# Attention and feed-forward on 8 cores: the first two silus moved behind the softmax, gate and up products of tiles 4 to 6 in front of the first down products

## The chip, the cores and the metric

One Trainium2 chip, 8 of its cores, each running the same program on its own 256 rows of the output. The metric is the device time of the slowest core in microseconds (us), lower is better. Engines are called PE (TensorE), DVE (VectorE), ACT (ScalarE), POOL (GpSimd) and SP (SyncE).

## The reference

The input x has 2048 rows of 512. `xn` is its layer norm. Two branches read `xn`:

```python
qkv = xn @ Wqkv + bqkv                      # q, k, v of width 128
attn = softmax(q @ k.T / sqrt(128))         # one head, 2048 x 2048
s = (attn @ v) @ Wo + bo
gate = silu(xn @ Wg.T);  up = xn @ Wu.T     # 1792 inner columns
g = silu((gate * up) @ Wd.T)
out = x + s * g
```

`Wg`, `Wu` and `Wd` are int4 values times a float scale for every group of 128 inputs (or of 128 inner columns for `Wd`). So a product is made for each group of 128 and scaled per output when it is added up.

## The kernel before, in words

**Tiles.** The 1792 inner columns are 14 tiles of 128. A tile's gate and its up are made of 4 groups each, `("g", tile, at)` and `("u", tile, at)` with `at` 0 to 3. A tile's down product is 4 items `("y", tile, j)`, one for each 128 of the 512 outputs. Each item is 2 matmuls of 128x256 (the high and the low half of a number split into two f16 values), and two items make a *pair*, which fills one PSUM bank. `FFN_ITEMS` is the written-out order of all 168 items, 84 pairs. PE works through it in order. A pair's bank is free again when both items are drained.

**Draining.** `drained_by_vector` says who takes an item out of PSUM. ACT (`drain`, L532) writes the first group of a tile (`at` 0) as scale times product into `g32`/`u32`, and the down items into a ring `y_part`. DVE (`accumulate`, L773) adds later groups onto `g32`/`u32`. For tiles 0, 1, 2, 4 and 5 (`POOL_ADDS`) the last group is written by ACT into a part of `y_part` and added by POOL (`add_gate_up`, L400). POOL also adds each tile's down items to `ysum` (`add_y`, L386).

**From gate and up to down.** For tiles 2u and 2u+1 together: `silu(u)` on ACT (L547), `make_h(u)` on DVE (L787, silu times up), `h_hi(u)` on ACT (L553, the high half as f16), `h_lo(u)` on POOL (L392, the rest). Only then can PE make the items `y` of these two tiles.

**Attention.** Keys are taken in 8 rounds `kp` of 256. PE makes `scores(kp)` (L1201) and adds minus the maximum to them (`subtract_maximum`, L1210). ACT makes the exponential twice (L609 as f16, L611 as f32), DVE writes their difference (`p_lo`, L910), and PE multiplies with the values (`weighted_values`, called PV here, L1225), 4 rounds behind. The result is divided by its sum on DVE (`normalise_o`, L924 and L927), turned on PE (`transpose_o`, L1237), split on ACT and DVE (`o_hi` L625, `split_o` L933) and multiplied with Wo on PE (`attention_out`, L1246).

**Order.** All queues are written out by hand. Each engine runs its own list in order and stops at the first wait that isn't met. The items are made at these places: pairs 0 to 9 between the projections, pairs 10 to 15 in score rounds 0 to 2, pairs 16 to 18 in rounds 5 to 7 (`early_product(EARLY + kp - 5)`), pair 19 after PV(4), pairs 20 to 22 between the last PVs, and from 23 on one after another. From pair 25 on, PE waits for pair n-5 to be drained. Pairs 16 to 19 in front of that use banks 7 and 5 in turn, so pair 19 waits until pair 17 is drained. `transpose_o` stands behind pair 28 and `attention_out` behind pair 33.

**In the kernel before** pairs 16 to 19 are the down items of tiles 0 and 1, all drained by ACT. They need `h_lo(0)`, and so `silu(0)` and `h_hi(0)` stand in ACT's list ahead of the first exponential. The exponential and silu lie in different function tables of ACT, and a load of a table stands ahead of each change.

Of the kernel before, what the change touches and what calls it, by code (L numbers as in the profile page):

```python
# [31 lines left out]
HT = HID // P  # L32
# [40 lines left out]
WARM = 80  # L73


def ffn_items():

    def gate_up(u):
        return [(kind, 2 * u + b, g) for b in range(2) for g in range(HT) for kind in "gu"]

    def down(tile):
        return [("y", tile, j) for j in range(HT)]

    steps = []
    for u in range(PAIRS):
        gu = gate_up(u)
        if u == 0:
            steps.append(gu)
        elif u == 1:
            steps.append(gu + down(0) + down(1))  # L90
        elif u == 2:
            steps.append(gu)
        else:

            ys = down(2 * u - 4) + down(2 * u - 3)
            if u < PAIRS - 1:
                steps.append([item for n in range(HT) for item in gu[4 * n:4 * n + 4] + ys[2 * n:2 * n + 2]])
            else:
# [9 lines left out]
FFN_ITEMS = [item for step in FFN_STEPS for item in step]  # L108

APART_Y = (9, 10, 11, 12)  # L110
FIRST_Y = 4
EARLY = FIRST_Y * HT
POOL_ADDS = (0, 1, 2, 4, 5)
AHEAD = EARLY + HT
MAIN = 2


def drained_by_vector(item):

    kind, tile, at = item  # L120
    if kind == "y":
        return tile == OT - 1 or (tile in APART_Y and at < 2)
    return 0 < at < (HT - 1 if tile in POOL_ADDS else HT)


# [15 lines left out]
def build(nc, x, xT, wqkv, wo, columns, gate_q, up_q, down_q, outT):  # L141
    with ExitStack() as ctx:
# [167 lines left out]
        def _(pool):  # L310
# [84 lines left out]
            def add_gate_up(tile):  # L395

                for n, (kind, dst) in enumerate((("g", g32), ("u", u32))):
                    pool.wait_ge(*drained((kind, tile, HT - 1)))
                    pool.wait_ge(*drained((kind, tile, HT - 2)))
                    nc.gpsimd.tensor_tensor(dst[:, tile // 2 % G_RING, tile % 2, :],  # L400
                                            dst[:, tile // 2 % G_RING, tile % 2, :],
                                            y_part[:, tile % Y_RING, n, :], ALU.add
                                            ).then_inc(s["gu_added"], 1)

            normalise_group(0)
# [19 lines left out]
            split_k(4)  # L425
            add_gate_up(1)
            add_gate_up(2)
            for kp in range(KP):

                if kp == 2:  # L430
                    h_lo(0)


            add_y(0)
            add_y(1)
            for u in range(MAIN, len(FFN_STEPS)):
                if u == MAIN:
                    add_gate_up(FIRST_Y)
                if u < PAIRS:
                    h_lo(u - 1)  # L440
                if u == MAIN:
                    add_gate_up(FIRST_Y + 1)
                for tile in (2 * u - 4, 2 * u - 3):
                    if u > MAIN and not drained_by_vector(("y", tile, HT - 1)):
                        add_y(tile)

            pool.wait_ge(s["residual_landed"], 16)
# [10 lines left out]
        def _(act):  # L458
# [53 lines left out]
            def drain(item):  # L512
                kind, tile, at = item
                act.wait_ge(*produced(item))
                if kind == "y":
                    if tile >= Y_RING:
                        act.wait_ge(s["y_added"], tile - Y_RING + 1)
                    if tile in POOL_ADDS:
                        act.wait_ge(s["gu_added"], both_added(tile))
                    dst, scale = y_part[:, tile % Y_RING, at, :], down_dq[:, at, tile:tile + 1]  # L520
                elif added_by_pool(item):
                    if tile >= Y_RING:
                        act.wait_ge(s["y_added"], tile - Y_RING + 1)
                    dst, scale = ((y_part[:, tile % Y_RING, 0, :], gate_dq) if kind == "g" else
                                  (y_part[:, tile % Y_RING, 1, :], up_dq))
                    scale = scale[:, tile, at:at + 1]
                else:
                    if tile // 2 >= G_RING:
                        act.wait_ge(s["h_ready"], tile // 2 - G_RING + 1)
                    dst = (g32 if kind == "g" else u32)[:, tile // 2 % G_RING, tile % 2, :]  # L530
                    scale = (gate_dq if kind == "g" else up_dq)[:, tile, at:at + 1]
                nc.scalar.activation(dst, ffn_out(item), ACT.Copy, scale=scale  # L532
                                     ).then_inc(s["act_drained"], 1)

            def silu(u):
# [4 lines left out]
                    act.wait_ge(s["gu_added"], both_added(2 * u + 1))  # L540
                else:
                    act.wait_ge(*drained(("g", 2 * u + 1, HT - 1)))
                if u:
                    act.wait_ge(s["h_ready"], u)
                if u == 1:
                    act.wait_ge(*drained(early(AHEAD - 1)[1]))
# [32 lines left out]
            for c in range(2, NG):  # L579
# [12 lines left out]
                store_v(c - 1)  # L592
                store_k_hi(c)
            store_k32(NG - 1)
            drain_early(7)
            drain_early(8)
            silu(0)
            nc.scalar.activation(act_warm[:], ident[:, 0:1], ACT.Exp)
            store_v(NG - 1)
            drain_early(11)  # L600
            h_hi(0)
            drain_early(12)


            for kp in range(KP):
                act.wait_ge(s["score_product"], kp + 1)
                if kp >= P_RING:
# [2 lines left out]
                                     ).then_inc(s["p_hi_ready"], 1)  # L610
                nc.scalar.activation(scores_of(kp), scores_of(kp), ACT.Exp, scale=exp_scale[:, 0:1]  # L611
                                     ).then_inc(s["exp_done"], 1)
                if kp >= KP - 3:
                    drain_early(EARLY + kp - (KP - 3))
                if kp == 5:
                    act.wait_ge(s["wo_fit_ready"], 1)
                    nc.scalar.activation(wo16[:, 0, :], wo32[:], ACT.Copy, scale=fit[:, 3:4]
                                         ).then_inc(s["wo_hi_ready"], 1)

            drain_early(AHEAD - 1)  # L620

            def o_hi():

# [26 lines left out]

            for u in range(MAIN, len(FFN_STEPS)):
                for n, item in enumerate(i for i in FFN_STEPS[u] if not drained_by_vector(i)):
                    if n == 2 and u < PAIRS:
                        silu(u - 1)
                    if n == 6 and u < PAIRS:
                        h_hi(u - 1)
                    if n == 8 and u == u_last:
                        last_silu(0)
                    if n == 2 and u == u_last + 1:
                        last_h_hi(1)  # L660
                    drain(item)
                if u == MAIN:
                    o_hi()
                if u == u_last:
                    last_h_hi(0)
                    store_attention(0)
# [17 lines left out]
        def _(dve):  # L684
# [64 lines left out]
            def accumulate(item):  # L749
# [17 lines left out]
                        else:  # L767
                            dve.wait_ge(s["y_added"], tile)
                else:
                    dve.wait_ge(*drained((kind, tile, at - 1)))  # L770
                    dst = (g32 if kind == "g" else u32)[:, tile // 2 % G_RING, tile % 2, :]
                    scale = (gate_dq if kind == "g" else up_dq)[:, tile, at:at + 1]
                nc.vector.scalar_tensor_tensor(dst, ffn_out(item), scale, dst, ALU.mult, ALU.add  # L773
                                               ).then_inc(s["dve_drained"], 1)

# [124 lines left out]

            accumulate_early(9)
            accumulate_early(10)
            make_h(0)
            split_v(4)
            for kp in range(KP):
                if kp < 3:
# [9 lines left out]
                if kp == 3:  # L916
                    fit_wo()
                if kp == 6:
                    wo_lo()

            def normalise_o():
                sums = o_ps[:, 0:QT * (D + 1)].rearrange("p (q e) -> p q e", e=D + 1)
# [67 lines left out]
        def _(pe):  # L990
# [99 lines left out]
            def ffn_product(item):  # L1090
# [3 lines left out]
                if n % 2 == 0:  # L1094
# [4 lines left out]
                        pe.wait_ge(s["up_landed"], 16)  # L1099
                    elif pair == 1:  # L1100
                        pe.wait_ge(s["q32_ready"], 1)
                    elif pair == EARLY + 1:
                        pe.wait_ge(s["max_reduced"], QT * NG)
                        pe.wait_ge(s["wo_fit_ready"], 1)
                    elif pair < AHEAD:
                        wait_for_pair(pair - 2)
                    elif pair < AHEAD + F_RING:
                        if pair == AHEAD:
                            pe.wait_ge(s["gate_rest_landed"], 16)
                            pe.wait_ge(s["up_rest_landed"], 16)  # L1110
# [214 lines left out]
```

## Time and profile before

| | |
|---|---|
| median of 3 runs | 123.04 us (122.69 to 123.39) |
| the profiled execution's own time | 122.56 us |
| its span on the slowest core (core 0), first to last instruction | 120.8 us |
| spans of the 8 cores | 118.7 to 120.8 us |
| busy: PE, DVE, ACT, POOL | 96.8, 88.2, 81.7, 72.4 us |
| mean granted TensorE clock, core 0 | 0.971 |

The span is the time from the first to the last instruction on one core, and the 1.8 us that the execution's time is longer lie around it. All rows are of core 0. A row of the timeline gives the start, the duration, engine, line, operation, output and inputs, and in brackets how long the engine was idle before and on whom it waited. Durations of neighbours overlap by about 0.1 us, since an instruction starts while the one before it still empties its pipeline. So the distance between starts is what an instruction costs in a queue.

### The profile page before, as it was taken

How to read it: one execution, taken by the hardware profiler on the slowest of the kernel's cores; microseconds unless marked ns; L12 is line 12 of the kernel's file. 1: busy time of each engine (PE TensorE's matmuls, PEld its weight loads, DVE VectorE, ACT ScalarE, POOL GpSimd, SP SyncE). 2: the span in 40 equal slices, each digit the busy share in tenths (PEclk: the TensorE clock that was granted, in tenths of full speed). 3: DMA queues.
4: the chain of work that ended last, by engine and by line, in shares of the span. 5: the costliest groups of instructions: out<-in, count | busy, mean ns of one | idle time of the engine just before them, and what ended most of it. 6: DMA issues, size and time to landing. Idle time of an engine off the chain costs nothing.

```text
span 120.8 us, 2774 instructions; the slowest of 8 cores (118.7 to 120.8 us)
## 1 busy us (share of the span) xinstructions
PE 96.8 (80%) x964; PEld 79.6 (66%) x964; DVE 88.2 (73%) x221; ACT 81.7 (68%) x170; POOL 72.4 (60%) x82
## 2 busy tenths in 40 slices
PE   6940957497899999999969699996999999986400
PEld 6930955376569679678848598984987777664200
DVE  0036795799798955959847944469889998999890
ACT  3002332839737757546999779998889898969650
POOL 7006469869937806117062001988199999999982
PEclk9998599999999999999999999999999999999995
DMA  1999999999999999996000000000000000000005
GB/s 43 168 290 275 332 311 207 228 237 204 162 179 163 163 173 188 159 166 133 13 0 0 5 0 0 5 0 3 0 0 0 5 3 0 0 0 0 5 3 174
DMA packets 6318, 12.07 MB, mean 100 GB/s; under 512 B 288, under 2 KB 2976, under 8 KB 6176
## 3 DMA queue, kind: packets, MB, share of 16 engines
q0 software_dynamic: 2256, 5.51, 28.9%
q1 hardware_dynamic: 3088, 5.24, 15.4%
q10 hardware_dynamic: 960, 1.14, 3.7%
q8 instruction: 8, 0.13, 0.4%
q14 instruction: 6, 0.05, 0.2%
HBM read 16.87 MB, written 0.52 MB: 144 GB/s over the span
## 4 chain that ended last, share of the span: by engine, by line
PE 36%; ACT 17%; DVE 16%; POOL 11%; issue 11%; DMA 6%; POOLq 1%; DVEq 0%; ACTq 0%
PE bank L1128 15%; PE bank L1036 7%; DMA x_rows<-x 6%; PE bank L1000 5%; PE bank L1063 4%; ACT y_part L532 3%; DVE u L773 3%; DVE bn L697 3%; POOL x_rows L327 3%; DVE xnT L722 2%; POOL x_mul L364 2%; ACT L547 2%; ACT p L609 2%; ACT bank L611 2%; DVE g L773 2%
## 5 line engine op out<-in xcount | busy, mean ns | idle before, releaser
L386 POOL TENSOR_TENSOR ysum<-ysum,y_part 128x1024 f32<-128x1024 f32 (+1 forms) x13 | 27.0, 2079 | 12.2 <-ACT y_part L532 11.2
L773 DVE SCALAR_TENSOR_TENSOR g<-bank,gate_dq,g 128x256 f32<-128x256 f32 x37 | 17.7, 478 | 7.8 <-PE bank L1128 4.6
L1128 PE MATMUL bank<-xnT,gate 128*128 128x256 f16 x112 | 21.3, 272 | 2.0 <-DVE u L773 0.8
L1128 PE MATMUL bank<-xnT,up 128*128 128x256 f16 x112 | 21.4, 272 | 0.0
L532 ACT ACTIVATE y_part<-bank,down_dq 128x256 f32<-128x256 f32 x44 | 18.1, 489 | 2.4 <-PE bank L1128 2.4
L773 DVE SCALAR_TENSOR_TENSOR u<-bank,up_dq,u 128x256 f32<-128x256 f32 x37 | 17.5, 474 | 0.0
L1128 PE MATMUL bank<-h,down 128*128 128x256 f16 x112 | 16.0, 272 | 1.6 <-DVE ysum_apart L757 0.5
L697 DVE BATCH_NORM_STATS2 bn<-x_rows 128x6 f32<-128x512 f32 x16 | 10.1, 680 | 8.0 <-DMA x_rows<-x 8.0
L1000 PE MATMUL bank<-ident,x_rows 128*128 128x128 f32 x64 | 9.6, 295 | 6.8 <-POOL x_rows L327 6.7
L1036 PE MATMUL bank<-xnT,wqkv 128*128 128x256 f16 (+1 forms) x72 | 12.7, 326 | 2.6 <-POOL wqkv L342 1.7
L1128 PEld LDWEIGHTS bank<-xnT,gate 128*128 128x128 f16 x112 | 9.7, 97 | 5.8 <-DVE u L773 2.2
L1128 PEld LDWEIGHTS bank<-h,down 128*128 128x128 f16 x112 | 10.4, 97 | 4.6 <-DVE u L773 1.6
L722 DVE TENSOR_TENSOR xnT<-bank,xnT 128x512 f16<-128x512 f32 x16 | 10.4, 684 | 3.8 <-ACT xnT L465 3.8
L1000 PEld LDWEIGHTS bank<-ident,x_rows 128*128 128x128 f32 x64 | 7.8, 151 | 8.0 <-issue 4.7
L364 POOL TENSOR_TENSOR x_mul<-var_eps,minus_half 128x4 f32<-128x4 f32 (+1 forms) x5 | 4.5, 899 | 13.1 <-DVE minus_mean L712 13.1
L1063 PE MATMUL bank<-wqkv,xnT 128*128 128x128 f16 x192 | 12.2, 219 | 0.0
L1063 PEld LDWEIGHTS bank<-wqkv,xnT 128*128 128x128 f16 x192 | 11.4, 98 | 0.6 <-POOL wqkv L342 0.3
L1128 PEld LDWEIGHTS bank<-xnT,up 128*128 128x128 f16 x112 | 10.9, 97 | 1.3
L1036 PEld LDWEIGHTS bank<-xnT,wqkv 128*128 128x128 f16 x72 | 6.7, 98 | 7.4 <-POOL wqkv L342 2.0
L465 ACT ACTIVATE xnT<-bank 128x512 f16<-128x512 f32 x16 | 9.0, 594 | 3.7 <-PE bank L1000 3.7
L508 ACT ACTIVATE x_rows<-x_rows,x_add,x_mul 128x512 f32<-128x512 f32 x5 | 4.1, 811 | 9.7 <-POOL x_add L367 9.7
L354 POOL TENSOR_TENSOR k<-k 128x512 f16<-128x512 f32 (+1 forms) x5 | 4.8, 965 | 9.6 <-ACT k L497 9.6
(125 smaller groups left out, 196.7 us busy)
## 6 DMA issues: line engine op xcount, KB each, us to landing
x_rows<-x SPq DMA_DIRECT2D x3, 1024.0 KB, 18.5
down<-down_q POOLq DMA_DIRECT2D x1, 1792.0 KB, 39.4
gate<-gate_q POOLq DMA_DIRECT2D x1, 1280.0 KB, 22.8
up<-up_q POOLq DMA_DIRECT2D x1, 1280.0 KB, 29.9
x_rows<-x SPq DMA_DIRECT2D x2, 512.0 KB, 9.2
wqkv<-wqkv ACTq DMA_DIRECT2D x1, 768.0 KB, 10.0
x_res<-xT SPq DMA_DIRECT2D x1, 512.0 KB, 26.6
gate<-gate_q POOLq DMA_DIRECT2D x1, 512.0 KB, 13.1
```

Of the source, the lines that this page charges most:

```text
L354: nc.gpsimd.tensor_tensor(k16[:, 1, rows_of(c)], k32[:, c % 2, 0:width(c)], k16[:, 0, rows_of(c)], ALU.subtract).then_inc(s["k_lo_ready"], 1)
L364: nc.gpsimd.tensor_tensor(x_mul[:, tiles], var_eps[:, tiles], minus_half[:, tiles], ALU.pow).then_inc(s["mul_ready"], 1)
L386: nc.gpsimd.tensor_tensor(ysum[:, js[0]:], ysum[:, js[0]:], y_part[:, tile % Y_RING, js[0]:], ALU.add).then_inc(s["y_added"], 1)
L465: nc.scalar.activation(xnT[:, 0, :, t * P:(t + 1) * P], xT_ps(t), ACT.Copy).then_inc(s["xn_hi_ready"], 1)
L532: nc.scalar.activation(dst, ffn_out(item), ACT.Copy, scale=scale).then_inc(s["act_drained"], 1)
L697: done = nc.vector.bn_stats(bn6[:, t, :], x_rows[:, t, :])
L722: nc.vector.tensor_tensor(xnT[:, 1, :, t * P:(t + 1) * P], xT_ps(t), xnT[:, 0, :, t * P:(t + 1) * P], ALU.subtract).then_inc(s["xn_lo_read ...
L773: nc.vector.scalar_tensor_tensor(dst, ffn_out(item), scale, dst, ALU.mult, ALU.add).then_inc(s["dve_drained"], 1)
L1000: last = nc.tensor.transpose(bank[xT_at(t)][:, i * P:(i + 1) * P], x_rows[:, t, i * P:(i + 1) * P], ident[:])
L1036: last = nc.tensor.matmul(out, wqkv16[:, w, i, w0:w0 + D], xnT[:, a, i, rows], start=(i == 0 and (w, a) == (0, 0)), stop=(i == HT - 1 and ...
L1063: last = nc.tensor.matmul(v_ps[:, n * D:(n + 1) * D], xnT[:, a, i, t * P:(t + 1) * P], wqkv16[:, w, i, 2 * D:3 * D], start=(i == 0 and (a, ...
L1128: last = nc.tensor.matmul(ffn_out(item), w, moving, start=(part == 0), stop=(part == 1))
```

## The change

It takes `silu(0)` and `h_hi(0)` out of ACT's list ahead of the exponentials, and the one-column exponential `act_warm`, which brings the table load, goes up to right behind `store_k32(NG - 1)`. `make_h(0)` leaves DVE's list there too. The pairs 16 to 19 become gate and up of tile 4, the pairs 20 to 27 gate and up of tiles 5 and 6, and the down items of tiles 0 and 1 become pairs 28 to 31. Tile 7 and the down items of tiles 2 and 3 are pairs 32 to 39. From pair 40 on the order is unchanged. Pairs 17 and 18 are drained by DVE, behind `p_lo(6)` and `p_lo(7)`. The first group of tile 5 is drained by DVE also, as a plain scaling. `silu(0)`, `silu(1)` and `h_hi(0)` come on ACT behind the last exponential. `transpose_o` goes behind pair 31, `attention_out` behind pair 36, `o_hi` ahead of the last four down items of tile 1, and `split_o` behind the first two vector items of step 3.

```diff
 def ffn_items():
-            steps.append(gu + down(0) + down(1))
+            steps.append(gu + gate_up(FIRST_Y))
         elif u == 2:
-            steps.append(gu)
+            steps.append(gate_up(FIRST_Y + 1, FIRST_Y + 2) + down(0) + down(1))
+        elif u == 3:
+            gu = gate_up(FIRST_Y + 3)
+            steps.append(gu[:4] + down(2) + gu[4:] + down(3))
...
+PARTS_AT = {0: 0, 1: 1, 2: 2, 4: 3, 5: 2}
...
 def drained_by_vector(item):
+    if tile == FIRST_Y + 1 and at == 0:
+        return True
...
 # POOL
-            for kp in range(KP):
-                if kp == 2:
-                    h_lo(0)
+            h_lo(0)
+            add_gate_up(FIRST_Y)
+            h_lo(1)
+            add_gate_up(FIRST_Y + 1)
             add_y(0)
             add_y(1)
-            for u in range(MAIN, len(FFN_STEPS)):
-                if u == MAIN:
-                    add_gate_up(FIRST_Y)
+            for u in range(MAIN + 1, len(FFN_STEPS)):
                 if u < PAIRS:
                     h_lo(u - 1)
-                if u == MAIN:
-                    add_gate_up(FIRST_Y + 1)
...
 # ACT: drain and silu
-                    if tile in POOL_ADDS:
-                        act.wait_ge(s["gu_added"], both_added(tile))
+                    for added in POOL_ADDS:
+                        if PARTS_AT[added] == tile:
+                            act.wait_ge(s["gu_added"], both_added(added))
...
-                if u:
+                if u > 1:
                     act.wait_ge(s["h_ready"], u)
...
 # ACT: its list
             store_k32(NG - 1)
+            nc.scalar.activation(act_warm[:], ident[:, 0:1], ACT.Exp)
             drain_early(7)
             drain_early(8)
-            silu(0)
-            nc.scalar.activation(act_warm[:], ident[:, 0:1], ACT.Exp)
             store_v(NG - 1)
             drain_early(11)
-            h_hi(0)
             drain_early(12)
...
-                if kp >= KP - 3:
-                    drain_early(EARLY + kp - (KP - 3))
                 if kp == 5:
+                    drain_early(EARLY)
...
+            silu(0)
             drain_early(AHEAD - 1)
+            silu(1)
+            h_hi(0)
...
-                    if n == 2 and u < PAIRS:
+                    if n == 2 and MAIN < u < PAIRS:
                         silu(u - 1)
-                    if n == 6 and u < PAIRS:
+                    if n == (2 if u == MAIN else 6) and u < PAIRS:
                         h_hi(u - 1)
+                    if u == MAIN and n == 8:
+                        o_hi()
...
-                if u == MAIN:
-                    o_hi()
...
 # DVE
             accumulate_early(10)
-            make_h(0)
             split_v(4)
...
                 if kp == 6:
+                    accumulate_early(EARLY + 1)
                     wo_lo()
+                if kp == 7:
+                    accumulate_early(EARLY + 2)
...
-                    if u == MAIN and n == 5:
+                    if u == MAIN and n == 2:
+                        make_h(0)
+                    if u == MAIN and n == 6:
                         normalise_o()
                     if n == (4 if u == MAIN else 3) and u < PAIRS:
                         make_h(u - 1)
-                    if u == MAIN + 1 and n == 0:
+                    if u == MAIN + 1 and n == 2:
                         split_o()
...
 # PE
+                    elif pair == EARLY:
+                        pe.wait_ge(s["gate_rest_landed"], 16)
+                        pe.wait_ge(s["up_rest_landed"], 16)
+                        wait_for_pair(pair - 2)
...
-                if n == 2 * AHEAD + 17:
+                if n == 2 * AHEAD + 23:
                     transpose_o()
-                if n == 2 * AHEAD + 27:
+                if n == 2 * AHEAD + 33:
                     attention_out()
```

## Rows read from the trace of the kernel before

**Rows 1.** Busy time by stretch: PE, PEld, DVE, ACT, POOL; then granted clock, DMA share, GB/s.
```profile
57.00:67.60 10.60, 8.37 (x76) 6.82 (x74) 7.92 (x19) 10.49 (x18) 2.53 (x3) 1.00 0.02 5
67.60:78.90 11.30, 11.29 (x148) 10.55 (x149) 6.01 (x16) 9.65 (x21) 3.67 (x2) 1.00 0.01 3
78.90:89.30 10.40, 9.39 (x86) 7.85 (x83) 8.43 (x22) 9.35 (x22) 7.01 (x8) 1.00 0.00 1
```
**Rows 2.** Timeline, ACT ahead of and at the first exponential.
```profile
55.02 0.47 ACT L532 ACTIVATE y_part<-bank,gate_dq 128x256 f32<-128x256 f32 x1 [1.20 <-PE bank L1128]
...
57.07 1.28 ACT L547 ACT_TABLE_LOAD   x1 [0.34 <-POOL u L400]
...
59.01 1.28 ACT L598 ACT_TABLE_LOAD   x1
...
60.42 0.67 ACT L503 ACTIVATE v<-bank,qkv_unscale 128x512 f16<-128x512 f32 x1
...
62.57 0.49 ACT L532 ACTIVATE u<-bank,up_dq 128x256 f32<-128x256 f32 x1
...
62.93 0.71 ACT L609 ACTIVATE p<-bank,exp_scale 128x512 f16<-128x512 f32 x1
```
**Rows 3.** Timeline, PE: last v products, pair 12, PV(0).
```profile
55.69 1.50 PE L1063 MATMUL bank<-wqkv,xnT 128*128 128x128 f16 x24
...
60.31 0.38 PE L1128 MATMUL bank<-xnT,gate 128*128 128x256 f16 x2
...
67.59 0.84 PE L1225 MATMUL bank<-v,p 128*128 128x129 f16 x12 [1.08 <-DVE u L773]
```
**Rows 4.** Chain that ended last: one pair, one PV round on PE.
```profile
69.31 0.44 PE bank L1128 x4
69.75 0.70 PE bank L1225 x12
```
**Rows 5.** Timeline, DVE: four accumulating drains in a row.
```profile
111.30 1.65 DVE L773 SCALAR_TENSOR_TENSOR ysum_apart<-bank,down_dq,ysum_apart 128x256 f32<-128x256 f32 x4
```
**Rows 6.** Timeline, ACT, PE and DVE at the end of the softmax.
```profile
73.00 0.70 ACT L609 ACTIVATE p<-bank,exp_scale 128x512 f16<-128x512 f32 x1
...
73.57 1.53 PE L1225 MATMUL bank<-v,p 128*128 128x129 f16 x24
...
74.36 0.69 DVE L910 TENSOR_TENSOR p<-bank,p 128x512 f16<-128x512 f32 x1 [1.80 <-ACT bank L611]
...
74.97 0.74 DVE L898 SCALAR_TENSOR_TENSOR wo<-wo,fit 128x512 f16<-128x512 f32 x1
...
75.11 0.60 PE L1128 MATMUL bank<-h,down 128*128 128x256 f16 x4
```
**Rows 7.** Timeline, all engines: from the turned attention to step 4's first group.
```profile
82.75 0.44 PE L1237 MATMUL bank<-ident,o_norm 128*128 128x128 f32 x2 [0.98 <-DVE o_norm L927]
...
83.22 0.47 ACT L625 ACTIVATE o<-bank,bqkv_sc 128x256 f16<-128x256 f32 x1 [0.23 <-PE bank L1237]
...
83.78 0.48 DVE L933 SCALAR_TENSOR_TENSOR o<-bank,bqkv_sc,o 128x256 f16<-128x256 f32 x1
...
85.39 1.47 PE L1246 MATMUL bank<-o,wo 128*128 128x256 f16 x12
...
89.53 0.84 ACT L532 ACTIVATE y_part<-bank,down_dq 128x256 f32<-128x256 f32 x2 [0.34 <-PE bank L1128]
...
90.83 0.48 DVE L773 SCALAR_TENSOR_TENSOR g<-bank,gate_dq,g 128x256 f32<-128x256 f32 x1 [0.20 <-PE bank L1128]
```
**Rows 8.** Timeline, POOL, DVE and PE: what paces the steps behind.
```profile
87.80 1.16 POOL L392 TENSOR_TENSOR h<-h 128x512 f16<-128x512 f32 x1 [2.76 <-ACT h L553]
88.92 4.86 POOL L386 TENSOR_TENSOR ysum<-ysum,y_part 128x1024 f32<-128x1024 f32 x2
...
93.39 0.47 DVE L773 SCALAR_TENSOR_TENSOR u<-bank,up_dq,u 128x256 f32<-128x256 f32 x1
...
94.01 0.38 PE L1128 MATMUL bank<-xnT,gate 128*128 128x256 f16 x2 [0.23 <-DVE u L773]
```

More of the change, by code:

```diff
@@ L73, with gate_up @@
 WARM = 80
+FIRST_Y = 4
 def ffn_items():
-    def gate_up(u):
-        return [(kind, 2 * u + b, g) for b in range(2) for g in range(HT) for kind in "gu"]
+    def gate_up(*tiles):
+        return [(kind, tile, g) for tile in tiles for g in range(HT) for kind in "gu"]
     def down(tile):
@@ L85, in ffn_items @@
     for u in range(PAIRS):
-        gu = gate_up(u)
+        gu = gate_up(2 * u, 2 * u + 1)
         if u == 0:
@@ L110 @@
 APART_Y = (9, 10, 11, 12)
-FIRST_Y = 4
 EARLY = FIRST_Y * HT
 POOL_ADDS = (0, 1, 2, 4, 5)
+PARTS_AT = {0: 0, 1: 1, 2: 2, 4: 3, 5: 2}
 AHEAD = EARLY + HT
@@ L401, in add_gate_up @@
                                             dst[:, tile // 2 % G_RING, tile % 2, :],
-                                            y_part[:, tile % Y_RING, n, :], ALU.add
+                                            y_part[:, PARTS_AT[tile], n, :], ALU.add
                                             ).then_inc(s["gu_added"], 1)
@@ L427, in _ @@
             add_gate_up(2)
-            for kp in range(KP):
-                if kp == 2:
-                    h_lo(0)
+            h_lo(0)
+            add_gate_up(FIRST_Y)
+            h_lo(1)
+            add_gate_up(FIRST_Y + 1)
             add_y(0)
             add_y(1)
-            for u in range(MAIN, len(FFN_STEPS)):
-                if u == MAIN:
-                    add_gate_up(FIRST_Y)
+            for u in range(MAIN + 1, len(FFN_STEPS)):
                 if u < PAIRS:
                     h_lo(u - 1)
-                if u == MAIN:
-                    add_gate_up(FIRST_Y + 1)
                 for tile in (2 * u - 4, 2 * u - 3):
-                    if u > MAIN and not drained_by_vector(("y", tile, HT - 1)):
+                    if not drained_by_vector(("y", tile, HT - 1)):
                         add_y(tile)
@@ L517, in drain @@
                         act.wait_ge(s["y_added"], tile - Y_RING + 1)
-                    if tile in POOL_ADDS:
-                        act.wait_ge(s["gu_added"], both_added(tile))
+                    for added in POOL_ADDS:
+                        if PARTS_AT[added] == tile:
+                            act.wait_ge(s["gu_added"], both_added(added))
                     dst, scale = y_part[:, tile % Y_RING, at, :], down_dq[:, at, tile:tile + 1]
                 elif added_by_pool(item):
[L522 to L525, printed above, removed]
+                    if tile == FIRST_Y + 1:
+                        act.wait_ge(s["gu_added"], both_added(2))
+                    dst, scale = ((y_part[:, PARTS_AT[tile], 0, :], gate_dq) if kind == "g" else
+                                  (y_part[:, PARTS_AT[tile], 1, :], up_dq))
                     scale = scale[:, tile, at:at + 1]
@@ L769, in accumulate @@
                 else:
-                    dve.wait_ge(*drained((kind, tile, at - 1)))
+                    if at:
+                        dve.wait_ge(*drained((kind, tile, at - 1)))
                     dst = (g32 if kind == "g" else u32)[:, tile // 2 % G_RING, tile % 2, :]
                     scale = (gate_dq if kind == "g" else up_dq)[:, tile, at:at + 1]
+                    if at == 0:
+                        nc.vector.tensor_scalar(dst, ffn_out(item), scale, None, ALU.mult
+                                                ).then_inc(s["dve_drained"], 1)
+                        return
                 nc.vector.scalar_tensor_tensor(dst, ffn_out(item), scale, dst, ALU.mult, ALU.add
@@ L1107, in ffn_product @@
                     elif pair < AHEAD + F_RING:
-                        if pair == AHEAD:
-                            pe.wait_ge(s["gate_rest_landed"], 16)
-                            pe.wait_ge(s["up_rest_landed"], 16)
                         pe.wait_ge(s["p_lo_ready"], KP - S_RING + 1 + pair - AHEAD)
```

## The prediction

> **What bounds the kernel now.** I read the busy time by stretch first, then the chain of waits, then the timeline of every engine from 53 to 96 us, and laid the changed order over it. Three stretches matter, each with another bound [rows 1]. From 57.0 to 67.6 us ACT is busy for 10.49 of 10.60 us and PE for 8.37. From 67.6 to 78.9 PE is busy for 11.29 of 11.30. From 78.9 to 89.3 PE is busy for 9.39 of 10.40. Behind that a loop runs through all engines: the last down pair of a step is drained by ACT, then ACT drains the next tile's first group, DVE adds the following groups (90.83, [rows 7]), and PE waits for DVE at 94.01 [rows 8].
>
> Costs in a queue are distances between starts. A pair on PE costs 0.44 us and a PV round 0.70 [rows 4]. A drain on ACT costs 0.36 (62.57 to 62.93, [rows 2]). On DVE four drains take 1.65 us; with 0.48 for the last alone that is 0.39 each [rows 5, 7], 0.78 a pair.
>
> **Part 1: ACT ahead of the softmax, -1.27 us.** Removed there: the silu load (57.07, 1.28 us), silu(0), and h_hi(0). Moved: the exp load of 1.28 us, which goes behind store_k32. ACT has 1.20 us of idle there, up to 55.02 [rows 2], so the load and the small exponential push two drains by about 0.15 us, which nobody waits for: they are done at 56.6 in any case. If that cover were gone, the price would be the load's 1.28 us. Then PE sets the pace. The v products end at 57.19 [rows 3], so store_v runs at 57.2 in place of 60.42 [rows 2]. Pair 12 still starts at 60.31 [rows 3], because PE was continuous up to there. A pair's last matmul ends 0.60 after its start [rows 6], and ACT drains it from 60.95 in two steps of 0.36, and the first exponential starts at 61.66. Before it started at 62.93 [rows 2]: -1.27 us. The score it needs is there by 60.31 + 0.44 + 0.38 = 61.1.
>
> Everything up to PV(0) hangs on that exponential through DVE's list (p_lo(0), pair 14, p_lo(1), pair 15), so PV(0) moves from 67.59 [rows 3] to 66.32, and the rounds behind it move along, since PE is full.
>
> The Trainium skill has a rule on this load ("ScalarE: Activation LUTs", section What ACT_TABLE_LOAD costs): a switch of table set costs the load of about 1.28 us and a drain of about 1.38 us more. The trace agrees with the first, and not with the second: the silu load starts at 57.07 and the load of the next set at 59.01, 1.94 us later, with a silu between them [rows 2]. By the page the gain of part 1 could be up to 1.38 us larger; PE's order at 60.31 forbids that here.
>
> **Part 2: pair 19 now waits for DVE, +1.0 us.** The bank of pair 19 is that of pair 17. Before, ACT drained pair 17 in time, and pair 19 started at 75.11, right behind PV(4) [rows 6]. Now DVE drains pair 17, and in its list that stands behind p_lo(6). p_lo(6) waits for the exponentials of round 6, and these start behind drain 16 and the copy of wo on ACT, as before: 73.00 [rows 6] less 1.27 is 71.73, and p_lo(6) at 74.36 [rows 6] moves to 73.09. It takes 0.61 (74.36 to 74.97). Pair 17 is drained at 73.70 + 0.39 + 0.48 = 74.57, and with the 0.15 us that a release of PE by DVE takes (93.39 + 0.47 to 94.01, [rows 8]), pair 19 starts at 74.72. PE is through with PV(4) at 73.57 - 1.27 + 1.40 = 73.70 [rows 4, 6]. So PE stands for 1.0 us, and of -1.27 there are -0.4 left (74.72 against 75.11).
>
> Freed on ACT: drains 17 and 18, 4 x 0.36, which brings the last exponential from 74.86 to 73.25 (PV(3) bounds it). That is of use to p_lo(7) only, and p_lo(7) now stands behind pair 17 and the wo split.
>
> **Part 3: DVE becomes the bound from 73 to 83 us, +1.2 us.** From p_lo(6) at 73.09 DVE's list has no gap: p_lo(6) 0.61, pair 17 0.78, wo split 0.65, p_lo(7) 0.61, pair 18 0.78, pair 20 0.78, h(0) 0.60, pair 21 0.78, h(1) 0.60, pair 22 0.78, the division 0.72. That ends at 80.78. ACT meanwhile loads the silu table from 74.4 to 75.7, and does silu(0), drain 19, silu(1), h_hi(0) at 78.0, drain 23 at 79.2, h_hi(1) at 79.9 and then g6.0 at 80.4, which ends at 80.9. So pair 25 is added at 81.0 and pair 26 at 81.8, and PE's pair 31, five behind 26, starts at 82.8. The Wo chain hangs on it:
>
> transpose_o 83.25; o_hi 0.47 later (82.75 to 83.22, [rows 7]) at 83.72; then on ACT four down items of tile 1, 84.10 to 85.52; g7.0 from 85.52 to 86.0; on DVE g7.1 and u7.1 from 86.1 to 86.87, and only then split_o, done at 87.35. attention_out starts at 87.50. PE is through with pair 36 at 86.23, so it stands for 1.3 us. Before, split_o ran at 83.78 and attention_out at 85.39 without a wait [rows 7]; there PE had done 34 pairs, now it has done 37. Three pairs are 1.31 us. So at equal work: 87.50 - 85.39 - 1.31 = +0.8 us. The old stall of 0.98 us ahead of transpose_o [rows 7] is in this sum. From pair 19 on, before took 85.39 - 75.11 = 10.3 us for 15 pairs, 3 PV rounds and 0.27 of turning, 9.0 us of work; the changed order takes 87.50 - 74.72 = 12.8 us for 18 pairs and the same, 10.3 us of work. So 2.5 us of waits, 1.3 of them here, stand where 1.3 us stood.
>
> **Part 4: the two down pairs of tile 3 side by side, +0.25 us.** Before, the last down pair of step 3 was released by PE alone: ACT waited 0.34 us for it at 89.53 [rows 7]. Now pairs 38 and 39 are neighbours; PE makes them 0.44 apart, ACT drains each in 0.72. So g8.0 is drained 0.28 us later still. With +0.8: +1.05 us at the entry of step 4. I take it as 1.0.
>
> **What carries it to the end.** Step 4 and all behind it are unchanged, and the loop has no spare time in which to win it back: the distance of its rounds is set by ACT, DVE and PE in turn [rows 7, 8]. POOL is near its bound too: h_lo and two add_y take 1.12 + 4.86 = 5.98 us a step [rows 8], about the step's own length. It must now do add_gate_up(5), add_y(0) and add_y(1) from 82.4 to 88.6, where it had 2.76 us of idle ahead of 87.80 [rows 8]. h_lo(2) waits for h_hi(2) at about 89.0 and starts 1.2 late, so POOL ends about level with the rest. The waits for the rest of the gate and up weights move from pair 20 to pair 16, about 67.9 us; the DMA share is 0.02 from 57 us on [rows 1], so they cost nothing. The plain scaling of tile 5's first group on DVE isn't in the trace in this place; I bound it by nothing and by the 0.39 of a drain and take 0.39.
>
> Sum: -1.27 + 1.0 - 0.13 (the wait of pair 19 that was there) + 1.2 + 0.25 = about +1.0 us. On the profiled execution's 122.56 us that is 123.6. The median of the runs stands 0.48 higher, so 124.0.
>
> **Rivals.**
> *A. The 1.27 us come through (faster).* One mechanism: pair 17 is drained before PE is done with PV(4) at 73.7. For it: ACT is 1.4 us freer in these rounds. Against: DVE can't start it before p_lo(6) ends. It decides the sign only if part 3 is also mild, since DVE's full list starts there; each 0.1 us that p_lo(6) is earlier gives 0.1. With no stall the list begins 1 us sooner and the whole ends at -0.1 to -0.8 us: 122.2 to 122.9. Chance 0.15.
> *B. attention_out finds its operand.* If ACT gets to g7.0 about 1.3 us earlier than I work out, part 3 falls to -0.1, and the entry of step 4 is -0.2 us: 122.8 (same). For it: ACT's waits there are chained through three engines and my sum of 15 terms may be 0.5 off. Against: the order of the lists, which is fixed. An intermediate stall of half the size gives 123.4. Chance of the two 0.27.
> *C. POOL takes over.* If h_lo(2) starts at 89.6 rather than 89.0, each later step on POOL is 5.98 us, and the end moves to +1.6: 124.6. Chance 0.10.
> *D. PE's clock falls in the two new stops of 1.0 and 1.3 us.* Its granted share is 1.00, the level of 2.4 GHz, through the stops of 1.08 and 0.98 us that are there now [rows 1, 3, 7]. At the lower level, 1.2 GHz, a pair takes twice its 0.44 us; four such pairs add 1.8 us: 125.8. The Trainium skill's "TensorE: Matmul & The Clock Gate" (The HAM clock gate) says that the clock follows how busy PE has lately been, which speaks for such a risk; the rows show no fall from 57 us on. Chance 0.03.
> The forecast has the rest, 0.45.
>
> **How the numbers follow.** The bound for a change that can be told from none is 0.5%, 0.62 us: 122.42 to 123.66. Faster: most of A, 0.12. Same: the rest of A, 0.03, and B, 0.30. Slower: the forecast, C and D, 0.58. The range goes from A's upper half, 122.5, to C with the 0.35 us by which the runs differ at most from their median, 124.8. The forecast's own range is 123.5 to 124.5.
>
> **What would show it.** First exponential (L609) 1.3 us sooner relative to the v products; PV(0) with it; PE idle about 1 us ahead of pair 19, released by DVE's u (L773); DVE without a gap of note from 73 to 81 us; PE idle about 1.3 us ahead of L1246, released by DVE L933; the h_lo that POOL starts at 87.80 now [rows 8] about 1.2 us later; steps from 4 on as long as before. It is wrong if L1246 doesn't wait, or if the steps behind absorb the delay.

## The result and the profile after

The changed kernel takes 124.16 us (median of 6 runs, 123.79 to 124.44), the kernel before on the same chip 123.22 us (6 runs, 122.69 to 123.49). The ratio is 1.0082, with a 95% interval of 1.0053 to 1.0110: 0.9 to 1.0 us slower, beyond the 0.5% that this measurement can tell. The forecast was 124.0 us.

The profiled execution takes 124.14 us, and its slowest core is core 1 with a span of 122.3 us. On that core everything up to the last v products comes 0.63 us later than on core 0 of the execution before: they start at 56.32, where [rows 3] have 55.69. No edit lies ahead of that point in PE's order. So times of the profile after are compared less 0.63 us, and I write them as "56.32 (55.69)".

The timeline of the changed kernel, core 1, at ACT's start of the softmax, with the rows that answer to [rows 2, 3]:

```profile
54.35 0.19 ACT L598 ACTIVATE act_warm<-ident 128x1 f32<-128x1 f32 x1
...
55.65 0.47 ACT L535 ACTIVATE y_part<-bank,gate_dq 128x256 f32<-128x256 f32 x1 [1.11 <-PE bank L1142]
...
56.32 1.50 PE L1076 MATMUL bank<-wqkv,xnT 128*128 128x128 f16 x24
...
57.86 0.69 ACT L505 ACTIVATE v<-bank,qkv_unscale 128x512 f16<-128x512 f32 x1 [0.50 <-PE bank L1076]
...
60.48 0.47 ACT L535 ACTIVATE y_part<-bank,gate_dq 128x256 f32<-128x256 f32 x1 [1.93 <-PE bank L1142]
...
62.30 0.69 ACT L610 ACTIVATE p<-bank,exp_scale 128x512 f16<-128x512 f32 x1
...
66.94 0.84 PE L1239 MATMUL bank<-v,p 128*128 128x129 f16 x12 [0.93 <-DVE u L782]
```

ACT, which had no idle worth naming here before, now waits 1.93 us for PE. The first exponential starts at 62.30 (61.67), 1.26 us sooner than in [rows 2], and PV(0) at 66.94 (66.31), 1.28 us sooner than in [rows 3].

The end of the softmax, in answer to [rows 6]:

```profile
72.36 0.70 ACT L610 ACTIVATE p<-bank,exp_scale 128x512 f16<-128x512 f32 x1
...
72.92 1.53 PE L1239 MATMUL bank<-v,p 128*128 128x129 f16 x24
...
73.71 0.69 DVE L918 TENSOR_TENSOR p<-bank,p 128x512 f16<-128x512 f32 x1 [1.80 <-ACT bank L612]
...
74.71 0.47 DVE L782 SCALAR_TENSOR_TENSOR u<-bank,up_dq,u 128x256 f32<-128x256 f32 x1
75.10 0.74 DVE L907 SCALAR_TENSOR_TENSOR wo<-wo,fit 128x512 f16<-128x512 f32 x1
75.12 1.28 ACT L550 ACT_TABLE_LOAD   x1
...
75.33 0.38 PE L1142 MATMUL bank<-xnT,gate 128*128 128x256 f16 x2 [0.88 <-DVE u L782]
```

PE is through with PV(4) and stops until DVE has drained u of pair 17 at 75.18. The page counts 0.88 us, to the modelled end of the last PV matmul; from start to start it is 2.41 us for two PV rounds of 0.70. Pair 19 starts at 75.33 (74.70): of the 1.27 us, 0.4 are left. And DVE, which waited 1.80 us ahead of p_lo(6), had room for pair 17 just there.

The stretch that answers to [rows 7, 8]:

```profile
83.79 0.38 PE L1251 MATMUL bank<-ident,o_norm 128*128 128x128 f32 x2
...
84.20 0.47 ACT L628 ACTIVATE o<-bank,bqkv_sc 128x256 f16<-128x256 f32 x1 [0.64 <-PE bank L1251]
84.58 1.56 ACT L535 ACTIVATE y_part<-bank,down_dq 128x256 f32<-128x256 f32 x4
86.00 0.50 ACT L535 ACTIVATE g<-bank,gate_dq 128x256 f32<-128x256 f32 x1
...
86.60 0.48 DVE L782 SCALAR_TENSOR_TENSOR g<-bank,gate_dq,g 128x256 f32<-128x256 f32 x1 [2.57 <-ACT g L535]
87.00 0.47 DVE L782 SCALAR_TENSOR_TENSOR u<-bank,up_dq,u 128x256 f32<-128x256 f32 x1
87.39 0.47 DVE L944 SCALAR_TENSOR_TENSOR o<-bank,bqkv_sc,o 128x256 f16<-128x256 f32 x1
...
88.01 1.47 PE L1260 MATMUL bank<-o,wo 128*128 128x256 f16 x12 [1.14 <-DVE o L944]
...
92.43 0.48 DVE L782 SCALAR_TENSOR_TENSOR g<-bank,gate_dq,g 128x256 f32<-128x256 f32 x1 [1.59 <-ACT g L535]
...
95.61 0.38 PE L1142 MATMUL bank<-xnT,gate 128*128 128x256 f16 x2 [0.23 <-DVE u L782]
```

The chain stands there as a stair: turned (83.79), o_hi, four down items, g7.0 on ACT (86.00), then g7.1 and u7.1 on DVE after 2.57 us of idle, split_o at 87.39, attention_out at 88.01 (87.38). PE waits 1.14 us. PE's stop for DVE in step 4 stands at 95.61 (94.98), 0.97 us later than the 94.01 of [rows 8], and g8.1 on DVE at 92.43 (91.80), 0.97 us later than in [rows 7].

POOL, first of the changed kernel, then of the kernel before (where `add_y(0)` and `add_y(1)` ran there, and its end):

```profile
79.35 1.16 POOL L400 TENSOR_TENSOR h<-h 128x512 f16<-128x512 f32 x1 [16.91 <-ACT h L556]
...
84.31 4.85 POOL L394 TENSOR_TENSOR ysum<-ysum,y_part 128x1024 f32<-128x1024 f32 x2
89.60 1.16 POOL L400 TENSOR_TENSOR h<-h 128x512 f16<-128x512 f32 x1 [0.43 <-ACT h L556]
...
108.52 8.32 POOL L394 TENSOR_TENSOR ysum<-ysum,y_part 128x1024 f32<-128x1024 f32 x5
116.88 0.72 POOL L453 TENSOR_TENSOR ysum<-ysum,attnT 128x256 f32<-128x256 f32 x1
```

```profile
75.09 5.33 POOL L386 TENSOR_TENSOR ysum<-ysum,y_part 128x1024 f32<-128x1024 f32 x2 [11.03 <-ACT y_part L532]
...
113.51 1.51 POOL L386 TENSOR_TENSOR ysum<-ysum,y_part 128x512 f32<-128x512 f32 x1 [0.16 <-ACT y_part L532]
115.42 0.73 POOL L451 TENSOR_TENSOR ysum<-ysum,attnT 128x256 f32<-128x256 f32 x1 [0.41 <-issue]
```

`add_y(0)` and `add_y(1)` start at 84.31 (83.68) in place of 75.09, right in front of `h_lo(2)`. From 79.35 us to its final product POOL stands still only once, for 0.43 us, and there it waits for ACT's `h_hi(2)`. Its last five adds run as one block and the final product starts right behind them. In the kernel before there were small waits at that place, one of them for ACT. POOL's final product starts at 116.88 (116.25) in place of 115.42: +0.83 us, and the run is 0.9 us longer. So at the end both measures agree, PE's loop (+0.97) and POOL (+0.83), and the profile alone can't say which of them sets it.

### The profile page after: what moved, and what is told of

Its sections match the earlier page's. It is cut to its first block, busy times and chain, and to the rows that moved or that the text cites. A ratio compares the mean times of both kernels' runs of the same rounds, so it can differ in the third digit from the quotient of the medians.

```text
span 122.3 us, 2773 instructions; the slowest of 8 cores (120.2 to 122.3 us)
## 1 busy us (share of the span) xinstructions
PE 98.4 (80%) x964; PEld 79.9 (65%) x964; DVE 89.3 (73%) x223; ACT 79.0 (65%) x166; POOL 71.8 (59%) x82
## 3 DMA queue, kind: packets, MB, share of 16 engines
q10 hardware_dynamic: 960, 1.14, 4.0%
## 4 chain that ended last, share of the span: by engine, by line
PE 33%; issue 23%; DVE 15%; POOL 13%; DMA 6%; ACT 5%; POOLq 1%; DVEq 0%; ACTq 0%
PE bank L1142 12%; PE bank L1076 7%; PE bank L1049 6%; DMA x_rows<-x 6%; PE bank L1013 5%; DVE bn L700 3%; DVE u L782 3%; POOL x_rows L335 3%; DVE xnT L725 2%; POOL x_mul L372 2%; POOL g L408 2%; DVE g L782 2%; ACT y_part L535 1%; DVE ysum_apart L782 1%; ACT xnT L467 1%
## 5 line engine op out<-in xcount | busy, mean ns | idle before, releaser
L400 POOL TENSOR_TENSOR h<-h 128x512 f16<-128x512 f32 x6 | 7.0, 1163 | 17.3 <-ACT h L556 17.3
```

The costliest lines, as they stand in the source:

```text
L400: nc.gpsimd.tensor_tensor(h16[:, u % H_RING, 1], h32[:, u % 2], h16[:, u % H_RING, 0], ALU.subtract).then_inc(s["h_lo_ready"], 1)
```

## The experiments

Each ran in 5 rounds, in three groups, beside runs of the kernel before on the same chip (its medians there: 122.51, 122.60 and 122.72 us, 23 or 24 runs). Ratios are to those. Two theories were open: **the stops of PE** (pair 19, attention_out) set the loss, or **POOL** does, by when it can start and by what it has to do.

### The changed kernel again (e0)

> The changed kernel again, as the reference for the runs beside it. Both theories: ratio to the kernel before 1.006 to 1.010, 124.2 us.

Measured: 123.73 us, ratio 1.0092 (1.0061 to 1.0122). The result repeats. In this profile, core 5 (v products at 55.61, so plus 0.08), POOL's final product starts at 116.18 (116.26), against 116.25 in the first, so places read from different cores agree to 0.01 us here once they are laid on the v products.

### Pair 17 ahead of p_lo(6) (e1)

```diff
+                if kp == 6:
+                    accumulate_early(EARLY + 1)
                 dve.wait_ge(s["p_hi_ready"], kp + 1)
...
                 if kp == 6:
-                    accumulate_early(EARLY + 1)
                     wo_lo()
```

> DVE drains pair 17 ahead of p_lo(6), in idle time of DVE, in place of behind it. Theory of the stops (the two stops of PE set the loss): pair 19 starts right behind PV(4), 1.0 us sooner; DVE's full list starts 0.5 us sooner, since p_lo(7) no longer waits behind pair 17; the end comes 0.6 to 0.8 us sooner than with the change, 123.5 us. Rival (POOL sets the end, by when its h_lo(0) can start): 0.5 us sooner, 123.7. Rival (PE's stop is paid back anyway): no difference to the changed kernel, 124.2.

Measured: 122.98 us, ratio 1.0037 (1.0018 to 1.0057): 0.7 us less than the changed kernel beside it (1.0092). The timeline of this kernel, core 5 (v products at 56.04, so less 0.35 to compare):

```profile
73.44 0.69 DVE L920 TENSOR_TENSOR p<-bank,p 128x512 f16<-128x512 f32 x1 [1.02 <-ACT bank L612]
...
78.85 1.16 POOL L400 TENSOR_TENSOR h<-h 128x512 f16<-128x512 f32 x1 [16.68 <-ACT h L556]
...
87.01 1.47 PE L1261 MATMUL bank<-o,wo 128*128 128x256 f16 x12 [1.14 <-DVE o L945]
...
115.89 0.72 POOL L453 TENSOR_TENSOR ysum<-ysum,attnT 128x256 f32<-128x256 f32 x1
```

DVE's wait ahead of p_lo(6) is 1.02 in place of 1.80 us: pair 17 went into idle time. PE has no wait at pair 19 any more. The stop ahead of attention_out is the same 1.14 us, but it comes 0.7 us sooner. So the position of one pair in DVE's list costs 0.7 us of the whole. Both theories allow this, since POOL's end moved by 0.7 as well, from 116.25 to 115.54.

### split_o ahead of g7.1 (e2)

```diff
-                    if u == MAIN + 1 and n == 2:
+                    if u == MAIN + 1 and n == 0:
                         split_o()
```

> split_o goes back ahead of g7.1 in DVE's list; all else as changed. Both theories: PE no longer stops ahead of attention_out, which starts 1.1 us sooner relative to pair 36. Theory of the stops: step 4 and the end come 1.0 us sooner than with the change, 123.2 us, about the kernel before. Rival (POOL sets the end): h_lo(2) still waits for add_y(1) and for ACT's h_hi(2) behind the down items of tile 2, and starts at most 0.2 us sooner, and the end with it: 124.0 us, while step 4 on PE starts 1.0 us sooner and waits later.

Measured: 123.36 us, ratio 1.0065 (1.0040 to 1.0090), 0.3 us less than the changed kernel by the ratios, and the two intervals overlap. It is the profile that decides. PE and POOL of this kernel, core 1 (v products at 55.66, so plus 0.03):

```profile
86.07 1.47 PE L1260 MATMUL bank<-o,wo 128*128 128x256 f16 x12
...
88.79 1.16 POOL L400 TENSOR_TENSOR h<-h 128x512 f16<-128x512 f32 x1 [0.28 <-ACT h L556]
...
90.09 0.60 PE L1142 MATMUL bank<-h,down 128*128 128x256 f16 x4 [0.37 <-POOL h L400]
...
93.83 0.38 PE L1142 MATMUL bank<-xnT,gate 128*128 128x256 f16 x2 [0.23 <-DVE u L782]
...
115.98 0.72 POOL L453 TENSOR_TENSOR ysum<-ysum,attnT 128x256 f32<-128x256 f32 x1
```

The stop ahead of attention_out is gone, and PE stands in step 4 at 93.86 in place of 94.98: 1.1 us sooner. POOL's final product starts at 116.01 in place of 116.25: 0.24 us sooner. PE now waits 0.37 us for POOL's h_lo(2). Of the 1.1 us some 0.9 are lost between step 4 and the end, on POOL, as the rival had it.

### Both, and the wo split ahead of p_lo(6) (e3)

```diff
+                if kp == 6:
+                    accumulate_early(EARLY + 1)
+                    wo_lo()
                 dve.wait_ge(s["p_hi_ready"], kp + 1)
...
-                    if u == MAIN + 1 and n == 2:
+                    if u == MAIN + 1 and n == 0:
```

> Pair 17 and the wo split ahead of p_lo(6), and split_o ahead of g7.1. Theory of the stops: both gains add, 1.7 us sooner than with the change, 122.4 us. Rival (POOL sets the end): only the 0.5 us by which h_lo(0) comes sooner counts, 123.7 us, and POOL runs without a gap from h_lo(0) to its last add.

Measured: 122.96 us, ratio 1.0032 (1.0014 to 1.0050), as with pair 17 alone (1.0037). That is 0.8 us less than the changed kernel beside it (123.73); the theory of the stops wanted 1.7 less, the rival 0.5. Both new stops of PE are removed and the kernel is still slower than before. Core 5 (v products at 56.07, less 0.38):

```profile
78.86 1.16 POOL L400 TENSOR_TENSOR h<-h 128x512 f16<-128x512 f32 x1 [16.68 <-ACT h L556]
...
88.63 1.16 POOL L400 TENSOR_TENSOR h<-h 128x512 f16<-128x512 f32 x1
...
93.48 0.38 PE L1142 MATMUL bank<-xnT,gate 128*128 128x256 f16 x2 [0.23 <-DVE u L782]
...
107.73 1.47 PE L1142 MATMUL bank<-h,down 128*128 128x256 f16 x12 [0.78 <-POOL h L400]
...
115.85 0.72 POOL L453 TENSOR_TENSOR ysum<-ysum,attnT 128x256 f32<-128x256 f32 x1
```

PE is at 93.10 in step 4, 1.9 us ahead of the changed kernel and 0.9 ahead of the kernel before (94.01, [rows 8]). POOL runs from 78.86 to its final product without one wait, and starts that at 115.47, level with before (115.42), while PE waits for POOL's `h_lo` at 107.73. Against e1, which keeps the stop ahead of attention_out, PE is 1.2 us sooner in step 4 (94.27 there), and POOL's final product 0.07 (115.54 there). POOL sets the end.

### The kernel before without the two table loads (e4)

```diff
-                nc.scalar.activation(silu_of(u), g32[:, u % G_RING], ACT.Silu)
+                nc.scalar.activation(silu_of(u), g32[:, u % G_RING], ACT.Silu if u else ACT.Copy)
```

> The kernel before, with a plain copy in place of the silu of tiles 0 and 1 (so h of these two tiles is gate times up), which drops both table loads ahead of the softmax and keeps the order of all queues. Theory: the 1.1 to 1.3 us that ACT loses ahead of the first exponential set the pace up to the end, and no other engine is level with it, since POOL and PE hang on the same softmax: 1.1 us faster than before, ratio 0.990 to 0.992. Rival (the gain is lost in PE's full stretch or on POOL): ratio 0.997 to 1.000.

Measured: 121.51 us, ratio 0.9900 (0.9868 to 0.9932). The first exponential starts at 62.06 on core 2, where the v products start at 55.93 (less 0.24: 61.82), 1.1 us sooner than in [rows 2]. 1% of 122.6 is 1.2 us at the end. This kernel leaves out the silu of tiles 0 and 1, so its output is not the one wanted and it shows only the price of the loads. So what part 1 gains is worth its full amount if the order of the queues behind it stays.

### POOL relieved: the first two down items of tiles 0 and 1 on DVE (e5, e10)

```diff
-APART_Y = (9, 10, 11, 12)
+APART_Y = (0, 1, 9, 10, 11, 12)
...
-                dve.wait_ge(s["y_added"], APART_Y[0])
+                dve.wait_ge(s["y_added"], 9)
...
-                    if u == MAIN and n == 8:
+                    if u == MAIN and n == 6:
                         o_hi()
```

With the three moves of e3:

> Pair 17, the wo split and split_o moved as in the run with all three, and the first two down items of tiles 0 and 1 drained by DVE into ysum_apart, where DVE has 2.6 us of idle; POOL's add_y(0) and add_y(1) are half as large (1.85 us less). Theory (POOL sets the end once the stops are gone): 1.2 to 1.8 us faster than the run with the three moves alone less what the loop of the steps allows, ratio to the kernel before 0.993 to 0.996. Rival (POOL is not the bound, something in the steps is): ratio 1.002 to 1.004, as without the relief.

Measured: 122.05 us, ratio 0.9943 (0.9919 to 0.9966). It is faster than the kernel before and than the changed one. Core 7 (v products at 55.77, less 0.08):

```profile
82.67 0.87 DVE L760 TENSOR_SCALAR ysum_apart<-bank,down_dq 128x256 f32<-128x256 f32 x2
83.45 0.87 DVE L782 SCALAR_TENSOR_TENSOR ysum_apart<-bank,down_dq,ysum_apart 128x256 f32<-128x256 f32 x2
...
87.45 1.16 POOL L400 TENSOR_TENSOR h<-h 128x512 f16<-128x512 f32 x1 [1.24 <-ACT h L556]
...
93.03 0.38 PE L1142 MATMUL bank<-xnT,gate 128*128 128x256 f16 x2 [0.23 <-DVE u L782]
...
114.66 0.73 POOL L453 TENSOR_TENSOR ysum<-ysum,attnT 128x256 f32<-128x256 f32 x1
```

PE in step 4 is where it was in e3 (92.95 against 93.10), and POOL's last product starts 0.9 us sooner (114.58 against 115.47). The items also leave ACT's list, but PE gained only 0.15 us by it up to step 4. POOL's two adds ahead of `h_lo(2)` took 2.68 us in place of 4.85 (expected was 1.85 less, measured 2.2), and `h_lo(2)` then waited 1.24 us for ACT, so 0.9 us of it reached `h_lo(2)` and the end. The time followed POOL.

Without the three moves, on the changed kernel alone:

> The changed kernel with only the first two down items of tiles 0 and 1 on DVE; pair 17, the wo split and split_o as in the change. Theory: ACT reaches g7.0 0.7 us sooner, so the stop ahead of attention_out shrinks from 1.1 to 0.4 us, and POOL no longer holds h_lo(2) back: ratio to the kernel before 1.002 to 1.004. Rival (the stops of PE are paid whatever POOL does): 1.007 to 1.009.

Measured: 123.18 us, ratio 1.0030 (1.0012 to 1.0048). The stop ahead of attention_out is 0.42 us, as worked out from ACT's two drains less. The stop at pair 19 is still there with 0.88 us. On core 6 (v products at 56.07, less 0.38) PE's stop in step 4 stands at 94.63 (94.25) and `h_lo(2)` at 88.62 (88.24), both 0.73 us sooner than in the changed kernel, so this run doesn't tell the two theories apart.

### POOL held back in the kernel before (e6)

```diff
                 for tile in (2 * u - 4, 2 * u - 3):
+                    if tile == 2:
+                        nc.gpsimd.memset(spare[:], 0.0)
```

> The kernel before, with a fill of a spare 128x1024 tile (0.99 us, as the fill of ysum at the start takes) in POOL's list between h_lo(2) and add_y(2). Theory (POOL has almost no slack from 87.8 us on in the kernel before either): about 0.5 us slower, ratio 1.003 to 1.006. Rival (POOL has a microsecond of slack, and the step's loop alone sets the end): ratio 0.999 to 1.001.

Measured: 123.54 us, ratio 1.0076 (1.0050 to 1.0102), 0.9 us for a fill that takes 0.96. I had expected half of it back. Core 7 (v products at 55.80, less 0.11):

```profile
116.41 0.73 POOL L454 TENSOR_TENSOR ysum<-ysum,attnT 128x256 f32<-128x256 f32 x1 [0.41 <-issue]
```

POOL's final product starts at 116.30, 0.88 us later than before, while PE's stop in step 4 hasn't moved (94.17, so 94.06, against 94.01). POOL has no slack behind h_lo(2) in the kernel before either.

### Tile 8's first two down items on DVE (e8, e9)

In e8 on top of e5, in e9 on the kernel before; the places of `make_h`, `h_hi` and the last silu in step 6 move along with the two items.

```diff
-APART_Y = (0, 1, 9, 10, 11, 12)
+APART_Y = (0, 1, 8, 9, 10, 11, 12)
```

> The run with the relief, and the first two down items of tile 8 drained by DVE too: POOL 0.92 us less behind its h_lo(5), DVE 0.78 us more in step 6, ACT 0.71 less. Theory (POOL still sets the end of the run with the relief, since it has no gap from h_lo(2) on): 0.3 to 0.9 us faster than that run, ratio to the kernel before 0.987 to 0.992. Rival (DVE's full list at the end sets it): 0 to 0.5 us slower than that run, ratio 0.994 to 0.998.

> The kernel before with only that edit (tile 8's first two down items on DVE). Theory (in the kernel before, the loop of the steps and POOL are level, so POOL alone relieved brings nothing and DVE's 0.78 us in step 6 cost): ratio 0.999 to 1.005. Rival (POOL alone is the bound of the kernel before): ratio 0.993 to 0.996.

Measured: e8 121.90 us, ratio 0.9935 (0.9916 to 0.9955), not told apart from e5 (0.9943). e9 123.34 us, ratio 1.0050 (1.0029 to 1.0070). In e8, core 3 (v products at 55.78, less 0.09), PE and POOL at the end, and in e9, core 1 (56.06, less 0.37), POOL's last `h_lo`:

```profile
105.05 0.38 PE L1142 MATMUL bank<-xnT,gate 128*128 128x256 f16 x2 [0.78 <-DVE u L782]
...
108.26 1.27 POOL L394 TENSOR_TENSOR ysum<-ysum,y_part 128x512 f32<-128x512 f32 x1 [0.62 <-ACT y_part L535]
110.25 2.68 POOL L394 TENSOR_TENSOR ysum<-ysum,y_part 128x512 f32<-128x512 f32 x2 [0.73 <-ACT y_part L535]
113.27 1.35 POOL L394 TENSOR_TENSOR ysum<-ysum,y_part 128x512 f32<-128x512 f32 x1 [0.34 <-ACT y_part L535]
114.67 0.72 POOL L453 TENSOR_TENSOR ysum<-ysum,attnT 128x256 f32<-128x256 f32 x1
```

```profile
106.60 1.16 POOL L392 TENSOR_TENSOR h<-h 128x512 f16<-128x512 f32 x1 [0.58 <-ACT h L553]
```

POOL got 1.7 us of waits back in place of its work, and its last product starts as late as in e5 (114.58). PE waits 0.78 us for DVE at 105.05, as long as the two drains that DVE took over. In the kernel before the same edit cost 0.6 us. But e9 doesn't relieve POOL alone: it puts 0.78 us on DVE in the loop, and POOL's `h_lo(5)` starts 0.58 us later for it (106.23 against 105.65). What is shown of the kernel before is that holding POOL back costs its full price (e6), and that the loop has at most some 0.2 us of slack (0.78 added, 0.6 paid, an estimate; the interval of e9 allows 0.4). By both the two are level. Their pace says the same: in the steps of the kernel before, POOL's `h_lo` starts at 87.80, 93.74 and 99.68, 5.94 us apart, and PE's stops for DVE stand at 94.01, 100.01 and 106.01, 6.00 us apart. What relieving POOL alone would bring there was not measured.

### The two down pairs of tile 3 apart (e7, e11)

```diff
-            steps.append(gu[:4] + down(2) + gu[4:] + down(3))
+            steps.append(gu[:4] + down(2) + gu[4:6] + down(3)[:2] + gu[6:] + down(3)[2:])
```

> The run with the relief of POOL, and the two down pairs of tile 3 apart again (pairs 37 and 39, with gate and up between them). Theory: with POOL relieved the loop is the bound, and the 0.25 us that I put on the neighbouring pairs come back: ratio to the kernel before 0.002 lower than with the relief alone. Rival (POOL or DVE's end still sets the end): no difference between the two.

> The run with tile 8 on DVE too, and the two down pairs of tile 3 apart. Theory: if POOL is no longer the bound there, the 0.25 us of the neighbouring pairs show: ratio 0.002 lower than with tile 8 alone. Rival (POOL or DVE's end sets the end): no difference.

Measured: e7 121.84 us, ratio 0.9940 (0.9918 to 0.9962), against 0.9943 without it. e11 121.80 us, ratio 0.9929 (0.9907 to 0.9950), against 0.9935 without it. No difference that can be told. In e7, core 4 (v products at 55.55, so plus 0.14), PE in step 4 and POOL's final product:

```profile
92.52 0.38 PE L1142 MATMUL bank<-xnT,gate 128*128 128x256 f16 x2 [0.23 <-DVE u L782]
...
114.45 0.72 POOL L453 TENSOR_TENSOR ysum<-ysum,attnT 128x256 f32<-128x256 f32 x1
```

PE is 0.29 us sooner in step 4 than in e5 (92.66 against 92.95), and POOL's final product starts where it did (114.59 against 114.58). e5, e7, e8 and e11 all lie about 0.6% under the kernel before and can't be ranked.

## Why the prediction was right or wrong, point by point

**The number.** 124.0 was forecast and 124.16 measured, with a loss of 1.0 us forecast and 0.9 measured. The account of what carries the loss to the end was not right. That the number held in spite of it is luck in part: the loop and POOL were late by nearly the same (+0.97 and +0.83), so a sum along either of them gives it.

**Part 1, right in time, wrong in one detail.** -1.27 was forecast, -1.26 at the exponential and -1.28 at PV(0) are in the trace. The price of the load that was to move into ACT's idle was zero for another reason: there is no such load, though the description of the change says that act_warm brings it. act_warm at 54.35 has no table load ahead of it, and the first drain's idle is 1.11 us, little less than in [rows 2]. The changed kernel has two table loads, at the very start and at 75.12; the kernel before has four. The table that ACT loads at the start serves the exponential too, and only the silu in front made the second and third load necessary. e4 shows what the loads were worth: 1.2 us.

**Part 2, right.** Pair 19 was worked out for 74.72 and started at 74.70. e1 shows that the wait is DVE's order and nothing else.

**Part 3, right.** Pair 31 was worked out for 82.8 (82.72), the turning for 83.25 (83.16), attention_out for 87.50 (87.38). The stop is 1.14 by the profile, which counts to the modelled end of a matmul, 0.16 us behind the next possible start, so 1.3 as forecast. The plain scaling of tile 5's first group, taken as 0.39 without a row, took 0.39 (77.15 to 77.54).

**Part 4, right at step 4, without effect on the time where it was taken away.** The entry of step 4 came 0.97 us late, near the 1.05 worked out, which includes 0.25 for the neighbouring pairs. e7 took the neighbourhood away, and PE came to step 4 0.29 us sooner than in e5. But the ratios of e7 and e11 fell by only 0.03 and 0.06%, where 0.2% was expected, and POOL's final product in e7 didn't move. What the 0.25 us cost the whole in the changed kernel itself wasn't measured.

**What carries it to the end: the step that failed.** I wrote that the loop carries the delay and that POOL "ends about level with the rest". Level was right and its meaning wrong. I priced the rivals as if the stops were the whole path. Rival B, no stop ahead of attention_out, was to end at 122.8, 0.2 us under the kernel before; e2 measured 1.0065, 0.8 us over it. Rival A, no stop at pair 19, was to end at -0.1 to -0.8 us; e1 measured +0.45. And without both new stops (e3) it is +0.4, where the theory of the stops gives -0.8 (+0.9 less 1.7). The forecast itself had POOL's list: it gave POOL's adds as lasting to 88.6 (88.53 measured) and h_lo(2) at 89.0 (88.97). The prices of the rivals left that list out. add_y(0) and add_y(1) ran at 75 to 80 in the kernel before, in a time when POOL had nothing else. With the down items of tiles 0 and 1 made last, they come behind h_lo(1) and both adds of tile 4 and 5, directly in front of h_lo(2), and take 4.85 us. In the changed kernel that leaves POOL 0.43 us of slack ahead of h_lo(2), so of what PE gains behind h_lo(0) at most 0.43 us can pass. In e1 0.7 us passed, as h_lo(0) itself started 0.22 us sooner (78.50 against 78.72) and the 0.43 us came to it. In e2, with PE 1.1 us sooner in step 4, h_lo(2) still waited 0.28 us for ACT and started 0.15 us sooner (88.82), and POOL's final product came 0.24 us sooner. With both stops gone (e3) POOL has no wait from h_lo(0) to its final product. e5 shows it from the other side: 2.2 us less on POOL there turned +0.4 into -0.7 us.

**The other bounds.** The clock of PE stayed at 1.00 through both new stops, as in the kernel before, so rival D fell. Rival C, POOL alone over the loop by more than 0.6 us, didn't come: h_lo(2) started at 89.60 (88.97), where 89.0 was worked out.

## What to carry to other kernels

When a producer is moved behind others, ask which engine used its early results to fill idle time, and write that engine's list out from its first late start to the end. Two engines that are level hide each other: delaying POOL alone by 0.96 us cost 0.9 (e6), while bringing PE 1.2 us forward alone brought nothing that could be told (e3 against e1). So a sum along one of them can give the right size of a loss and the wrong size of a remedy. In lists that run in order, put a drain into the idle in front of a wait and not behind it; here one such pair was worth 0.7 us.

## What the runs showed of the hardware that I had not expected

The table that ACT loads at 1.8 us of the kernel, ahead of copies and scalings, served the exponential at 54.35 us without another load. Of four loads of 1.28 us, two were caused by one silu in front of the softmax, and dropping both was worth 1.2 us, less than their 2.57 us: in e4 ACT then waits 1.48 us for PE, up to 60.09. The drain that the Trainium skill adds to a switch ("ScalarE: Activation LUTs", section What ACT_TABLE_LOAD costs) isn't seen here either: the exponential ahead of the load ends at 75.10, the load starts at 75.12, and the silu 1.30 us behind that.
